# A hybrid conv/attention block with a spectral convolution: the last inverse-transform stage gets its operands swapped and is run in four column tiles

**Trace summary.** How to read it: one execution, slowest core, us unless ns; L and a number is a source line. 1 busy time by engine, 2 the same in 40 slices (tenths; PEclk the granted TensorE clock), 3 DMA queues, 4 the chain that set the end, 5 groups by cost and what they waited for, 6 DMA issues and landing times. The chain is left out here.

```text
span 4897.3 us, 149082 instructions
## 1 busy us (share of the span) xinstructions
PE 3879.8 (79%) x60937; PEld 3102.8 (63%) x60937; DVE 3021.3 (62%) x9964; ACT 2323.1 (47%) x5096; POOL 437.4 (9%) x644
## 2 busy tenths in 40 slices
PE   0788888888888888888885323499999799898788
PEld 0667776766777676766774311377777577665588
DVE  4467666676666666676666452377777677675511
ACT  0344545454444545454452111377777577665500
POOL 1010000101010000101000110011111111111100
PEclk9778788787878888787877556699999899998955
DMA  6100000000000000000000337533333533444374
GB/s 270 32 14 16 21 18 15 17 15 17 15 17 15 21 17 15 17 15 17 15 14 16 88 96 191 139 74 74 74 74 74 89 72 75 84 80 88 84 194 140
DMA packets 262344, 296.58 MB, mean 61 GB/s; under 512 B 129917, under 2 KB 196109, under 8 KB 256325
## 3 DMA queue, kind: packets, MB, share of 16 engines
q1 hardware_dynamic: 261777, 289.42, 23.1%
q0 software_dynamic: 32, 0.00, 0.0%
HBM read 155.85 MB, written 133.52 MB: 59 GB/s over the span
## 5 line engine op out<-in xcount | busy, mean ns | idle before, releaser
L1722 DVE COPY cm_W<-cm_ring 128x512 f32<-128x512 f32 x1472 | 956.8, 693 | 295.0 <-PE cm_ring L1591 281.2
L1681 ACT COPY cm_W<-cm_ring 128x512 f32<-128x512 f32 x1472 | 933.3, 700 | 330.8 <-PE cm_ring L1591 329.4
L1611 PE MATMUL cm_Zp<-cm_W,cm_X 128*16 128x128 f32 x23552 | 813.7, 276 | 21.0 <-issue 20.3
L1611 PEld LDWEIGHTS cm_Zp<-cm_W,cm_X 128*16 128x16 f32 x23552 | 581.8, 97 | 116.5 <-issue 34.2
L669 ACT ACTIVATE st_Pr<-st_Sm,st_nmax 128x196 f32<-128x196 f32 x1024 | 456.1, 447 | 303.3 <-DVE st_nmax L765 302.4
L616 PE MATMUL st_psF<-k_w2T,st_h 128*128 128x128 f32 x4096 | 577.2, 303 | 0.0
L1591 PE MATMUL cm_ring<-cm_V,cm_M 54*128 54x128 f16 x11776 | 511.8, 220 | 78.0 <-DMA cm_M<-mrows 47.7
L616 PEld LDWEIGHTS st_psF<-k_w2T,st_h 128*128 128x128 f32 x4096 | 563.0, 221 | 6.7 <-issue 5.1
L546 PE MATMUL st_psT<-k_ident,st_Pr 128*98 128x128 f32 x2048 | 383.3, 349 | 216.0 <-ACT st_h L698 205.2
L1591 PEld LDWEIGHTS cm_ring<-cm_V,cm_M 54*128 54x128 f16 x11776 | 347.8, 95 | 273.1 <-issue 223.8
L546 PEld LDWEIGHTS st_psT<-k_ident,st_Pr 128*98 128x98 f32 x2048 | 297.1, 164 | 327.9 <-ACT st_h L696 286.9
(11 more groups left out here) (289 smaller groups left out, 4917.5 us busy)
## 6 DMA issues: line engine op xcount, KB each, us to landing
st_strip<-xn_strips SPq DMA_DIRECT2D x32, 746.0 KB, 4.2
cm_Y<-y_bins SPq DMA_DIRECT2D x46, 512.0 KB, 4.1
zd<-cm_Zs SPq DMA_DIRECT2D x184, 128.0 KB, 4.0
cm_Zt<-zd SPq DMA_DIRECT2D x46, 512.0 KB, 3.6
yinv<-cm_Yi SPq DMA_DIRECT2D x46, 512.0 KB, 3.0
xn_strips<-pr_xpad SPq DMA_DIRECT2D x32, 490.0 KB, 9.9
cm_M<-mrows SPq DMA_DIRECT2D x48, 288.0 KB
y_bins<-fw_y SPq DMA_DIRECT2D x32, 384.0 KB
```

The source lines that it names most:

```text
L1611: mm = pe.matmul(Zp[32 * j:32 * j + 16, s // 4, P * (s % 4):P * (s % 4) + P], X[unit % 2][:, n, r, 1 - w:3 - w].rearrange("d v s b -> d (v ...
L1681: act.copy(w_part(r, 2 * k + n, 1), ring[n][:, 1, :].rearrange("d (s c) -> d c s", c=2 * BINS))\
L1722: v.tensor_copy(w_part(r, 2 * k + n, 0), ring[n][:, 0, :].rearrange("d (s c) -> d c s", c=2 * BINS))\
```

**Timings so far.**

- time, median of 3 runs: 4892.11 us (4891.48 to 4907.1)
- the profiled execution's own time: 4898.98 us
- its span: 4897.3 us
- PE, DVE, ACT busy over the span: 79%, 62%, 47%
- mean granted TensorE clock: 0.817
- the changed stage, from its first DMA issue to the end: 4645.0 to 4897.3 us

**Reference program.**

```python
def _stu_conv(phi, u, n):                      # n = 8192
    Vf = jnp.fft.rfft(phi, n=n, axis=0)
    Uf_p = jnp.fft.rfft(u, n=n, axis=1)
    Uf_m = jnp.fft.rfft(u * sgn3, n=n, axis=1)
    U_plus = jnp.fft.irfft(Vf[None, :, :, None] * Uf_p[:, :, None, :], n=n, axis=1)[:, :sl]
    U_minus = jnp.fft.irfft(Vf[None, :, :, None] * Uf_m[:, :, None, :], n=n, axis=1)[:, :sl]
    U_minus = U_minus * sgn[None, :, None, None]
    return (U_plus, U_minus)
...
    for i, frac in enumerate((1, 2, 4, 8)):    # four prefix lengths, weighted by a hard gumbel choice
        xi = x[:, :T // frac]
        si = _stu(xi, sigma, phi, M_u[i], M_phi_plus[i], M_phi_minus[i])
...
x = x + _L0_conv_ref(_gn(x), Wq, Wk, Wv, rel_h, rel_w)
t = _to_tokens(x)
t = t + _L1_attn_ref(_ln_t(t), ...)
t = t + _L1_ffn_ref(_ln_t(t), ...)
x = _from_tokens(t, x)
```

**Patch.** The table slice (rows x 32) becomes stationary and the values (rows x 512) move, so a job has 4 matmuls of 512 columns instead of 16 of 32. Each writes 32 partitions of one PSUM tile, a column tile of its own. The result now stands with time on the partitions. ScalarE, unused in this stage before, copies it to SBUF, four fp32 transposes turn it into a second PSUM tile, and VectorE adds all 512 columns in one instruction. PSUM goes from eight tiles to three of each kind. The transposes of a job are issued behind the matmuls of the next. Loads and stores stay as they were.

```diff
@@ -1751,20 +1751,23 @@
                         .then_inc(x_ready, 1)
 
 
-def spectral_inverse(nc, f2_dram, yinv, t_dram, out):
+def spectral_inverse(nc, ident, f2_dram, yinv, t_dram, out):
 
 
     with ExitStack() as ctx:
         def sem(name):
             return ctx.enter_context(nc.semaphore("iv_" + name))
 
-        SUB, NBUF, NBANK = 4, 6, 8
+        SUB, NBUF, NBANK = 4, 6, 3
         HALF_T = T // 2
         tT = ctx.enter_context(nc.sbuf_tensor("iv_t", [P, B, T], F32))
         f2 = ctx.enter_context(nc.sbuf_tensor("iv_f2", [P, 2, TAU, NBIN], F32))
         yt = [ctx.enter_context(nc.sbuf_tensor(f"iv_y{n}", [P, SUB, B * P], F32)) for n in range(NBUF)]
-        ps = [ctx.enter_context(nc.psum_tensor(f"iv_ps{n}", [P, B * SUB * NBIN], F32)) for n in range(NBANK)]
-        f2_in, t_in, done, added, o_stored = sem("f2_in"), [sem("t_in0"), sem("t_in1")], sem("done"), sem("added"), sem("o_stored")
+        rowmaj = [ctx.enter_context(nc.sbuf_tensor(f"iv_r{n}", [P, B * P], F32)) for n in range(NBANK)]
+        psR = [ctx.enter_context(nc.psum_tensor(f"iv_psR{n}", [P, B * P], F32)) for n in range(NBANK)]
+        psC = [ctx.enter_context(nc.psum_tensor(f"iv_psC{n}", [P, B * P], F32)) for n in range(NBANK)]
+        f2_in, t_in, done, turned = sem("f2_in"), [sem("t_in0"), sem("t_in1")], sem("done"), sem("turned")
+        copied, added, o_stored = sem("copied"), sem("added"), sem("o_stored")
         y_in = [sem(f"y_in{n}") for n in range(NBUF)]
         jobs = [(g, c, q) for g in (1, 0) for c in range(TAU // 2 // SUB) for q in range(2)]
         rows = [z_ - a for a, z_ in GROUPS]
@@ -1800,18 +1803,34 @@
 
         @block.tensor
         def _(pe):
+            def turn(n):
+                pe.wait_ge(copied, n + 1)
+                if n >= NBANK:
+                    pe.wait_ge(added, n - NBANK + 1)
+                for b in range(B):
+                    mm = pe.transpose(psC[n % NBANK][:, P * b:P * b + P], rowmaj[n % NBANK][:, P * b:P * b + P], ident[:])
+                mm.then_inc(turned, 1)
+
             pe.wait_ge(f2_in, 16)
             for n, (g, c, q) in enumerate(jobs):
                 pe.wait_ge(y_in[n % NBUF], 16 * (n // NBUF + 1))
                 if n >= NBANK:
-                    pe.wait_ge(added, n - NBANK + 1)
-                for b in range(B):
-                    for s in range(SUB):
-                        at = NBIN * (SUB * b + s)
-                        mm = pe.matmul(ps[n % NBANK][:, at:at + NBIN], yt[n % NBUF][0:rows[g], s, P * b:P * b + P],
-                                       f2[0:rows[g], g, 2 * (SUB * c + s) + q, :], start=(b == 0 and s == 0), stop=False,
-                                       skip_group_check=True)
+                    pe.wait_ge(copied, n - NBANK + 1)
+                for s in range(SUB):
+                    mm = pe.matmul(psR[n % NBANK][NBIN * s:NBIN * s + NBIN], f2[0:rows[g], g, 2 * (SUB * c + s) + q, :],
+                                   yt[n % NBUF][0:rows[g], s, :], start=True, stop=True)
                 mm.then_inc(done, 1)
+                if n:
+                    turn(n - 1)
+            turn(len(jobs) - 1)
+
+        @block.scalar
+        def _(act):
+            for n in range(len(jobs)):
+                act.wait_ge(done, n + 1)
+                if n >= NBANK:
+                    act.wait_ge(turned, n - NBANK + 1)
+                act.copy(rowmaj[n % NBANK][:], psR[n % NBANK][:]).then_inc(copied, 1)
 
         @block.vector
         def _(v):
@@ -1821,12 +1840,10 @@
                     v.wait_ge(t_in[0], 16 * B * STRIPS // 2)
                 if g == 0 and c == 0 and q == 0:
                     v.wait_ge(t_in[1], 16 * B * STRIPS // 2)
-                v.wait_ge(done, n + 1)
-                for b in range(B):
-                    part = view[:, q, b, NBIN * (1 - g):NBIN * (2 - g), SUB * c:SUB * c + SUB]
-                    ins = v.tensor_tensor(part, ps[n % NBANK][:, SUB * NBIN * b:SUB * NBIN * (b + 1)]
-                                          .rearrange("e (n a) -> e a n", n=SUB), part, ALU.add)
-                ins.then_inc(added, 1)
+                v.wait_ge(turned, n + 1)
+                part = view[:, q, :, NBIN * (1 - g):NBIN * (2 - g), SUB * c:SUB * c + SUB]
+                v.tensor_tensor(part, psC[n % NBANK][:].rearrange("e (b n a) -> e b a n", b=B, n=SUB), part, ALU.add)\
+                    .then_inc(added, 1)
 
 
 def program(nc, x, wq, wk, wv, rel_h, rel_w, theta, phi_ffn, w1, b1, w2, b2, g1, be1, g2, be2,
@@ -1876,7 +1893,7 @@
                              vrows, mrows, mgain)
             spectral_forward(nc, f1, u_dram, y)
         channel_mix(nc, g2_dram, gi_dram, y, vrows, mrows, mgain, zd, yinv)
-        spectral_inverse(nc, f2_dram, yinv, t_dram, out)
+        spectral_inverse(nc, ident, f2_dram, yinv, t_dram, out)
 
 
 # ---- launch: one core; inputs and outputs as the reference has them ----
```

**Estimate beforehand.** The prediction took the last stage as bound by TensorE, with DMA second after the change. From 4680 us, thirty jobs (99 us) and the last store (12 us) ended the span near 4795 us; it predicted 4796 us, range 4770 to 4840.

**After the run.** New time over old: 0.9838, so faster.

The change makes the kernel faster: 4816.02 us (median of 4 runs, 4811.67 to 4823.4) against 4893.09 us for the kernel before on the same chip, a ratio of 0.9838 with a 95% interval of 0.9816 to 0.986. That is 77 us or 1.6% less. The forecast was 4796 us with a range of 4770 to 4840.

The account below looks back on a forecast made before the run.

Parts of the forecast that it names:

- The main cause: Last stage, TensorE: overlapping column tiles cut its work from 6.8 to about 3.3 us a job at half clock.
- The rival that would have made the kernel slower: Last stage: 512-column matmuls in different column tiles do not overlap, 8.1 us a job, about 4935 us; chance of slower 0.04.
- TensorE's terms: Last stage, per job at half clock: matmuls 1.9 us and four transposes some 1.3 us, about 3.3 us of TensorE.
- the price of DMA: Last stage's loads: about 287 GB/s when full, 2.6 us for a job's 0.74 MB, 15 us for the tokens' second half.
- the larger of two sums: Thirty jobs behind the first token load: 30 x 3.3 = 99 us by TensorE, or 93 us by DMA.
- the sum by DMA: Thirty jobs behind the first token load: 93 us, with 2.6 us a job and 15 us for the tokens' second half.
- some 4 us of allowance: End of the span: near 4795 us, about 102 us less, with some lost to the two bounds meeting.
- The clock hardly matters: Last stage's thirty jobs: 99 us by TensorE at half clock or 93 us by DMA, so TensorE's clock changes little.

**Why the prediction was right, and where it was off by 20 us.**

**The main cause was right and is shown.** Four column tiles work at once, so TensorE's work per job fell from 6.83 us to 2.9 us at the same half clock. With all four matmuls of a job put on one column tile, and everything else kept, a job took 8.01 us at half clock and the kernel 4866.62 us, against 4816.02 us with four tiles and about 4892 us before. Making matmuls wider and weights narrower is thus not what helps; without overlap a job is slower than the old one, and that version gained its 24 us from the full clock that it was granted for its last sixteen jobs. (Its four matmuls also wrote the same PSUM addresses; whether the tile or the addresses kept them apart was not tried.) The forecast had read overlap from records of an earlier stage that lasted 276 ns and came 35 ns apart; the conclusion was right, though lasting longer than the spacing alone does not show it (before the change the narrow records, with 128-column weights, lasted 401 ns and came 213 ns apart). The rival that would have made the kernel slower (no overlap, 8.1 us a job, about 4935 us) had the job time right for half clock (its total missed the rise of the clock). It did not come about because the tiles do overlap: eight records of 512 columns took 1.94 us together, where they took 8 x 0.87 = 6.96 us in one tile. The Trainium skill, "TensorEngine Tiling (Array Packing)", section "Tiling Modes", says that tiles of 128x32 operate independently, four at a time, and the trace agrees: 6.96 us in one tile against 1.94 us in four, a factor of 3.6.

**TensorE's terms were right.** The forecast was 1.9 us for the matmuls at half clock and 1.3 us for the four transposes (by its own figures 0.75 x 0.8 / 0.5 = 1.2), from fp32 column-tiled matmuls and transposes of earlier stages. Measured: 1.86 us from the first matmul to the first transpose, and 1.05 us for the transposes. ScalarE's copy (0.59 us) and VectorE's single sum (0.69 us) run beside them, as forecast; VectorE sat idle 182 us waiting for TensorE before, so one sum in place of four could not show in the time.

**The step that failed is the price of DMA.** The forecast took the larger of two sums, 99 us by TensorE and 93 us by DMA, for the thirty jobs after the first load of tokens. Those jobs took 121 us, from the first matmul of job 3 to the end of the last sum:

- The first fourteen periods took 57.8 us instead of 14 x 3.3 = 46 us. A job loads 0.72 MB from 88 rows, every 4.07 us, at 177 GB/s and a DMA share of 0.70. The forecast divided the rate of a stretch by its share (198/0.69 = 287 GB/s), as if the idle 31% could be had. They can't, for these loads: with 96 rows instead of 88 the share was 1.02, the rate 259 GB/s, a job took 3.05 us, and the kernel 4791.72 us, 24 us less, with 9% more bytes. The share of 0.70 is what 11 full engines of 16 show (0.69), and in the trace 11 to 13 packets were under way at once for 97% of such a stretch, against 16 to 18 with 96 rows. The Trainium skill, "DMA: Bandwidth & Descriptors", section "Why a DMA increments its semaphore by 16 and not by 1", gives the rule: the number of engines is the largest up to 16 that divides the slowest dimension on both sides. By it a load of 44 x 2 rows gets 11 engines and one of 48 x 2 gets 16; the trace agrees, with shares of 0.70 and 1.02.
- The second half of the tokens made a gap of 18.2 us between two sums, where the forecast had one more job of 3.3 us. It had priced this load at 15 us, but only in the sum by DMA, which was the smaller one, so the load vanished. With DMA at its limit on both sides of it nothing hides it: with this load left out the stage was 13.8 us shorter.
- The last fifteen periods took 41.3 us against 49.5 forecast. Twelve of them took 37.3 us, 3.1 us each, most of it at the pace of the loads: DMA was full there at 250 GB/s, not 287, so it and TensorE (2.9 us) were nearly even. The last three took 3.9 us, since the granted clock had risen to full and their loads were there; neither was in the forecast.
- The start and the end of the chain, from job 3's first matmul to the next sum and the last sum itself, add 3.7 us that the forecast did not count.

The first two parts added 12 and 15 us, the third took 8 away, and with the fourth the jobs came out 22 us longer than the 99 us forecast. The stretch after the last sum took 16.6 us instead of 12. In it 5.4 MB were moved, against 4.2 MB in the same stretch before the change, so the first half's store, whose issue began only at 4776 us, was still under way; at the stretch's 326 GB/s the extra 1.2 MB are worth 3.7 of the 4.6 us, by this estimate. Against these 27 us, job 3 began at 4672.2 us in the profiled execution and not at 4680, and the forecast had added some 4 us of allowance (4680 + 99 + 12 is 4791, and it said 4795). So the span came out only 15 us over the forecast (4809.8 against 4795) and the median time 20 us (4816 against 4796), and part of that closeness is luck: the early start and the risen clock at the end were not foreseen.

**"The clock hardly matters" held, for a stronger reason than given.** The forecast said so because 99 us by TensorE at half clock stood beside 93 us by DMA. The granted clock stayed at 0.50 for nearly the whole stage, so the clock itself was not varied. With the matmuls cut to a quarter of their columns, TensorE was busy 45 to 52% of the steady stretches, and the stage lasted 171.5 us against 171.7. With DMA pacing the stage, cheaper matmuls brought nothing.

**What to carry to other kernels.**

When one operand slice has only 32 columns and TensorE is the limit, make it stationary and let the long operand move in four column tiles; check that the tiles are really four, since the same matmuls in one tile cost nearly four times as much (6.96 against 1.86 us a job) and lose at the same clock. Then price the next bound with the loads' own rate: a DMA share of about 0.7 can mean that eleven of sixteen engines are full, and padding can be worth more than the bytes it adds (24 us here). What has to be padded is the slowest dimension of both sides of the load, here from 44 to 48 in device memory and with it from 88 to 96 in SBUF. When two bounds come out nearly even, like the 99 and 93 us here, add the loads that fall outside the steady rhythm instead of taking the larger sum: 99 + 15 = 114 us would have come closer to the 121 measured.

**What the runs showed of the hardware that was not expected.**

- A stretch of narrow fp32 matmuls (128-column weights, 32 moving columns) kept TensorE busy without a gap for 205 us, and the granted clock stayed at 0.50 (1.2 GHz) throughout. With 512 moving columns in one column tile, also without a gap, it was 0.50 from 4691 to 4771 us and 1.00 (2.4 GHz) from 4790 to 4848 us. What raised it there is not settled by these runs. In the kernel after the change it also rose to 1.00 near 4788.5 us, in the last jobs, which no longer waited for loads; in the run with 96 rows and in the one without the second half of the tokens the last jobs did not wait either, and it stayed at 0.50.
- A narrow record cost 213 ns at half clock, but a record of 512 columns in one tile about 870 ns, or 1.7 ns a column, which makes 54 ns for 32 columns. Most of a narrow record's time was therefore not the moving data. That it was the load of 128 columns of weights fits the weight loads of the kernel before, busy 40.00 us of 40, but was not tried by itself.
- The job loads, in packets of 8 KB, moved 250 to 259 GB/s at a full DMA share; the stretch of the final store moved 326 GB/s at a share of 0.77. A store packet of 8 KB took 309 ns (median), one of a job load 531 ns. One rate for "DMA full" does not fit both.
